# Taking the next block's row indices two hidden groups later in a Perceiver layer with routed experts

## The chip, the cores and the metric

The kernel runs on one core of one Trainium2 chip. The metric is the device time of one execution in microseconds (us), the median of several runs. TensorE (PE) does the matrix products, VectorE (DVE) and ScalarE (ACT) the elementwise work, GpSimd (POOL) issues the indirect transfers, and SyncE (SP) issues the weight loads.

## The reference

The layer is cross attention of 8 x 64 queries on 8 x 1601 context rows, a second attention whose value width is zero (so it adds nothing), and a mixture of 8 experts of which each of the 512 tokens takes 2:

```python
x = x + _L0_xattn_ref(_layernorm(x, axis=-1), ctx_768, ctx_768, ...)
x = x + _L0_attn_ref(...)      # HD - ROPE == 0: an output of zeros
x = x + _L0_ffn_ref(_layernorm(x, axis=-1), ...)

# _L0_ffn_ref, with E = 8 experts, D = 512, H = 2048, top_k = 2
logits = jnp.einsum('bsd,de->bse', x, router_w) + router_b
gating = jax.nn.softmax(jnp.where(keep, logits, NEG_INF), axis=-1)
h = jax.nn.relu(jnp.einsum('td,edh->eth', xf, w1) + b1[:, None, :])
y = jnp.einsum('eth,ehd->etd', h, w2) + b2[:, None, :]
out = jnp.einsum('etd,te->td', y, gf)
```

## The kernel before

All products are made in float32 from two parts of each operand, a high one in the matmul format and a low one (operand minus high part): three matmuls for one product (`three_pass`, L419 to L423). ACT makes the high parts, DVE subtracts to get the low parts.

The attention fills about the first 757 us. The expert stage comes after it and is the only one that the change touches. The tokens of each expert are put into blocks of up to 256 rows. A block with over 128 rows is wide, else narrow. With these inputs there are eight blocks, one for each expert, in the order narrow, narrow, wide, wide, narrow, narrow, wide, wide. Every engine walks the same loop over blocks with its own code, and only semaphores order them.

A narrow block `b` works on 128 rows in four groups `g` = 0 to 3 of 512 hidden columns each. On PE (`narrow_block`) the order written out is: `hidden_group(b, g)` (12 matmuls), then for g = 2 `find_rows(b + 1)` (8 small matmuls that turn the selection matrix of the next block into row numbers and gates, in PSUM bank 7), then the 12 matmuls of `outputs` of group g - 1, then `turn_hidden(b, g)` (4 transposes). After group 3 it is `turn_rows(b + 1, ...)`, 8 transposes of the next block's gathered rows `xg_raw`, which waits until both gathers of the next block have landed, and behind it the 12 matmuls of `outputs` of group 3, which wait for `h_lo` of group 3.

On DVE a narrow block takes for each group: the low part of w2 of this group (`w2_low_piece`, L1089, from g = 1 on), two halves of the relu (L1293), `h_lo` (L1298), and the low part of w1 of group g + 2 (L1081; for g = 2 and 3 that belongs to the next block). At g = 1 `rows_in_use(b)` and `select_next(b)` come ahead of the relu. At the end of the block come w2 of the next block's group 0, `no_rows`, and `gathered_low(b + 1)` (`xg_lo`, L1179).

`take_rows(b + 1)` (L1163, L1164) copies the row numbers to `idx_next`, adds the two parts of the gates into `gate_next`, and signals `idx_ready`. POOL waits for it in `gather_rows(b + 1)` and issues two indirect transfers (L647) of 128 rows of 2 KB each from `xn_scratch` to `xg_raw`; after these it waits for the gated outputs of block `b` and adds them to the output with two more (L662, `add_rows`). SP loads 1 MB pieces of w1 and w2 (L499, L504) in a fixed order, each when DVE has made the low part from the buffer that it overwrites. ACT makes the high part of w1 of group g + 2 (L791) before the relu of group g, so a late weight load delays that relu.

Of the kernel before, what the change touches and what calls it, by code (L numbers as in the profile page):

```python
# [38 lines left out]
def bass_perceiver_layer_kernel(nc, x, ctx_t, wq, bq_t, wk, bk_t, wv, bv_t, wo, bo, router_w, router_b,  # L39
# [11 lines left out]
    STEPS = HEADS // 2  # L51
    SCALE = float(HD) ** -0.5
    E, _, HID = w1.shape
    KT = (NK + P - 1) // P
    KLAST = NK - (KT - 1) * P
# [40 lines left out]
    with ExitStack() as stack:  # L96
# [288 lines left out]
        def h_cols(c):  # L385

            return slice(c % 2 * BLOCK, (c % 2 + 1) * BLOCK)
# [4 lines left out]
        def turned_bank(i):  # L392

            return 3 if i < 2 else 6
# [487 lines left out]
        def _(dve):  # L882
# [194 lines left out]
            def w1_low_piece(group, piece, b=0):  # L1077

                slot = group % 2
                dve.wait_ge(w1_high, pieces_done(b, group, piece))  # L1080
                nc.vector.tensor_tensor(w_lo[slot][:, 0, piece_of(piece), :], w_raw[slot][:, 0, piece_of(piece), :],  # L1081
                                        w_hi[slot][:, 0, piece_of(piece), :].bitcast(F32),
                                        ALU.subtract).then_inc(w1_split, 1)

            def w2_low_piece(group, piece, b=0):

                slot = group % 2
                dve.wait_ge(w2_high, pieces_done(b, group, piece))
                nc.vector.tensor_tensor(w_lo[slot][:, 1, piece_of(piece), :], w_raw[slot][:, 1, piece_of(piece), :],  # L1089
                                        w_hi[slot][:, 1, piece_of(piece), :].bitcast(F32),  # L1090
                                        ALU.subtract).then_inc(w2_split, 1)
# [57 lines left out]
            def select(b, ranks, first_rank, who_of):  # L1149


                nc.vector.tensor_copy(who[:], who_of)
                nc.vector.tensor_scalar(key_cur[:], ranks, first_rank, None, ALU.subtract).then_inc(key_set, 1)
                dve.wait_ge(key_set, b + 1)
                for t in range(TT):
                    last = nc.vector.tensor_scalar(sel[:, t, :], slot_no[:], key_cur[:, 0, t:t + 1], None, ALU.is_equal)
                last.then_inc(sel_ready, 1)

            def take_rows(b):

                dve.wait_ge(idx_product, b + 1)
                found = ps[:, 7, 0:4 * BT].rearrange("p (u i) -> p u i", i=4)
                nc.vector.tensor_copy(idx_next[:], found[:, :, 0])  # L1163
                nc.vector.tensor_reduce(gate_next[:], found[:, :, 1:3], AX.X, ALU.add).then_inc(idx_ready, 1)  # L1164

            def rows_in_use(b):


                dve.wait_ge(idx_ready, b + 1)
                for u in range(BT):  # L1170
                    dve.wait_ge(y_taken[u], y_taken_by(b))
                dve.wait_ge(rows_moved, 64 * b + 32)
                nc.vector.tensor_copy(idx_cur[:], idx_next[:])
                nc.vector.tensor_copy(gate_cur[:], gate_next[:]).then_inc(gate_set, 1)

            def gathered_low(b):
                for half in range(2):
                    dve.wait_ge(xg_high, 2 * b + half + 1)
                    nc.vector.tensor_tensor(xg_lo[:, 2 * half:2 * half + 2, :],  # L1179
                                            ps[:, 4 + half, :].rearrange("p (k s) -> p k s", k=2),  # L1180
                                            xg_hi[:, 2 * half:2 * half + 2, :].bitcast(F32), ALU.subtract
                                            ).then_inc(xg_low, 1)

            def gate_rows(b):

                dve.wait_ge(y_ready, BT * b + 2)
                dve.wait_ge(gate_set, b + 1)
                dve.wait_ge(rows_moved, rows_moved_by(b))
                nc.vector.tensor_scalar(y_gated[:, 1, :], ps[:, 1, :], gate_cur[:, 1:2], None, ALU.mult).then_inc(y_taken[1], 1)

            def no_rows(b):

                dve.wait_ge(rows_moved, rows_moved_by(b))
                nc.vector.memset(y_gated[:, 1, :], 0.0).then_inc(y_taken[1], 1)
# [51 lines left out]
            def select_next(b):  # L1246
                expert_next = dve.value_load(table[0:1, bass.ds(b + 1, 1)], min_val=0, max_val=E - 1)
                select(b + 1, rank_e[:, bass.ds(expert_next, 1), :], base[:, bass.ds(b + 1, 1)],
                       who_e[:, bass.ds(expert_next, 1), :, :])

            with dve.Fori(0, blocks) as b:
                expert = dve.value_load(table[0:1, bass.ds(b, 1)], min_val=0, max_val=E - 1)

                nc.vector.tensor_copy(b1_cur[:], b1_sb[:, bass.ds(expert, 1), :]).then_inc(b1_set, 1)
                is_wide = dve.value_load(wide[0:1, bass.ds(b, 1)], min_val=0, max_val=1)
                with dve.If(is_wide > 0):
                    for c in range(HT):
                        cols = h_cols(c)
                        dve.wait_ge(h_high, HT * b + c + 1)
                        nc.vector.tensor_tensor(h_lo[:, cols], h_f32[:, cols], h_hi[:, cols].bitcast(F32),  # L1260
                                                ALU.subtract).then_inc(h_split, 1)
                        g = (c - 1) // 4
                        if c % 4 == 1 and g > 0:
                            w1_low_piece(g + 1, 1, b)
                        elif c % 4 == 2:
                            w2_low_piece(g + 1, 0, b)
                        elif c % 4 == 3:
                            w2_low_piece(g + 1, 1, b)
                        elif c % 4 == 0 and c > 0:
                            w1_low_piece(g + 2, 0, b)  # L1270
                        if c == 4:
                            rows_in_use(b)
                            select_next(b)
                        if c == HT // 2:
                            take_rows(b + 1)
                    w1_low_piece(HG + 1, 0, b)
                    w1_low_piece(HG + 1, 1, b)
                    dve.sem_inc(h_relu, HG)
                    gathered_low(b + 1)
                    gate_rows(b)  # L1280
                with dve.Else():
                    for g in range(HG):
                        if g > 0:
                            for piece in range(PIECES):
                                w2_low_piece(g, piece, b)
                        if g == 1:
                            rows_in_use(b)
                            select_next(b)
                        dve.wait_ge(h_ready, HT * b + 4 * g + 4)
                        for h in (h_f32, h_hi):  # L1290
                            for i in range(2, 4):
                                cols = slice(i * P, (i + 1) * P)
                                last = nc.vector.tensor_scalar(h[:, cols], ps[:, turned_bank(i), cols],  # L1293
                                                               b1_cur[:, 0, 4 * g + i:4 * g + i + 1], 0.0, ALU.add, ALU.max)
                        last.then_inc(h_relu, 1)
                        dve.wait_ge(h_high, HT * b + 4 * g + 4)
                        dve.wait_ge(h_relu, HG * b + g + 1)
                        nc.vector.tensor_tensor(h_lo[:], h_f32[:], h_hi[:].bitcast(F32), ALU.subtract).then_inc(h_split, 4)  # L1298
                        if g == 1:
                            take_rows(b + 1)  # L1300
                        for piece in range(PIECES):
                            w1_low_piece(g + 2, piece, b)
                    for piece in range(PIECES):
                        w2_low_piece(HG, piece, b)
                    no_rows(b)
                    gathered_low(b + 1)
# [320 lines left out]
```

## Time and profile before

| | |
|---|---|
| median of 3 runs | 1211.13 us (1207.57 to 1212.09) |
| time of the profiled execution | 1207.57 us |
| its span, first to last instruction | 1205.8 us |
| busy in the span: PE, DVE, ACT, POOL | 91%, 77%, 58%, 39% |
| expert blocks (first hidden product to the end) | 845.2 to 1205.8 us |
| mean granted TensorE clock | 0.967 of full speed |

Spans are measured inside the profiled execution; 1.8 us of its time lie around the span. Busy shares are averages over stages that have different limits. Four narrow blocks are visible as four stretches of some 38 us, and the four wide blocks take some 49 us each.

### The profile page before, as it was taken

The numbers are of one execution on the slowest core, as the hardware profiler recorded it, in microseconds if no ns is written. First come the engines' busy times: TensorE is split into PE (matmuls) and PEld (weight loads), VectorE is DVE, ScalarE is ACT, GpSimd is POOL, SyncE is SP. The second block draws the span as 40 slices with busy tenths as digits, with TensorE's granted clock in tenths as the row PEclk, the third lists the DMA queues.
The fourth block names the chain that finished last, engine by engine and source line by source line (L and its number), as shares of the span: only waits on it lengthen the run. The fifth ranks groups of instructions, "written<-read, shape, count | busy, mean of one in ns | idle before, by whom it ended". The sixth has DMA issues, their size and how long they took to land.

```text
span 1205.8 us, 22592 instructions
## 1 busy us (share of the span) xinstructions
PE 1102.9 (91%) x7196; PEld 1014.9 (84%) x7197; DVE 926.9 (77%) x2049; ACT 694.9 (58%) x1387; POOL 474.2 (39%) x416
## 2 busy tenths in 40 slices
PE   4899999999999999999999999767887999788995
PEld 4799999999999999999999999644666987667895
DVE  6578888988888888889888888876776565876554
ACT  3456566565565665655656656441566665655654
POOL 6355656656556556556556552000121011121011
PEclk9899999999999999999999999975999999899998
DMA  5221121121221221211211210422777656776663
GB/s 182 96 73 57 47 71 42 59 71 39 62 71 39 62 59 50 62 52 58 62 51 59 62 42 2 152 105 59 256 244 233 206 173 231 233 247 193 199 191 96
DMA packets 78320, 131.11 MB, mean 109 GB/s; under 512 B 11336, under 2 KB 36040, under 8 KB 78288
## 3 DMA queue, kind: packets, MB, share of 16 engines
q1 hardware_dynamic: 74272, 120.73, 30.9%
q0 software_dynamic: 4016, 9.96, 3.7%
q8 instruction: 19, 0.31, 0.1%
q14 instruction: 13, 0.11, 0.0%
HBM read 123.34 MB, written 7.34 MB: 108 GB/s over the span
## 4 chain that ended last, share of the span: by engine, by line
PE 74%; DVE 11%; issue 5%; ACT 4%; DMA 3%; DVEq 1%; POOL 0%; ACTq 0%; SPq 0%; POOLq 0%
PE ps L421 17%; PE ps L423 16%; PE ps L422 16%; PE ps L1372 7%; PE ps L1424 7%; PE ps L1408 4%; PE ps L1409 3%; DMA w_raw<-in_w_dram 2%; DVE w_lo L1081 2%; DVE w_lo L1089 2%; DVE mx L1017 1%; DVE k_mix L939 1%; DVE pt_mix L1031 1%; ACT probs L749 1%; PE ps L1384 1%
## 5 line engine op out<-in xcount | busy, mean ns | idle before, releaser
L562 POOL TENSOR_TENSOR ctx_hi<-ctx_raw,no_query 128x1152 fp32r<-128x1152 f32 x64 | 143.0, 2234 | 290.5 <-PE ps L423 281.5
L939 DVE SCALAR_TENSOR_TENSOR k_mix<-ps,bk_sb,k_mix 64x384 fp32r<-64x384 f32 (+1 forms) x256 | 162.3, 634 | 82.2 <-ACT k_mix L709 77.9
L749 ACT ACTIVATE probs<-ps,negmax 128x1152 f32<-128x1152 f32 x64 | 78.3, 1223 | 200.9 <-DVE negmax L1020 200.9
L421 PE MATMUL ps<-wv_hi,ctx_hi 128*128 128x256 f32 (+1 forms) x624 | 181.9, 291 | 6.7 <-DVE k_mix L939 6.5
L566 POOL TENSOR_TENSOR ctx_lo<-ctx_raw,ctx_hi 128x1152 fp32r<-128x1152 f32 x64 | 179.7, 2807 | 5.0
L423 PE MATMUL ps<-wv_hi,ctx_lo 128*128 128x256 f32 (+1 forms) x624 | 175.8, 282 | 0.0
L422 PE MATMUL ps<-wv_lo,ctx_hi 128*128 128x256 f32 (+1 forms) x624 | 175.0, 280 | 0.0
L709 ACT ACTIVATE k_mix<-ps,bk_sb 64x384 fp32r<-64x384 f32 (+1 forms) x256 | 150.8, 589 | 24.1 <-PE ps L423 19.6
L1031 DVE TENSOR_TENSOR pt_mix<-ps,pt_mix 128x384 fp32r<-128x384 f32 (+1 forms) x256 | 142.1, 579 | 1.4 <-ACT pt_mix L760 1.4
L421 PE MATMUL ps<-ctx_hi,wk_hi 128*128 128x384 f32 (+1 forms) x384 | 133.4, 347 | 0.0
L423 PE MATMUL ps<-ctx_hi,wk_lo 128*128 128x384 f32 (+1 forms) x384 | 132.3, 345 | 0.0
L422 PE MATMUL ps<-ctx_lo,wk_hi 128*128 128x384 f32 (+1 forms) x384 | 132.1, 344 | 0.0
L1017 DVE TENSOR_REDUCE mx<-ps 128x1 f32<-128x384 f32 (+1 forms) x256 | 128.4, 562 | 0.6 <-issue 0.2
L714 ACT CAST v_mix<-ps 128x256 fp32r<-128x256 f32 (+1 forms) x208 | 77.6, 373 | 85.3 <-PE ps L423 83.4
L421 PEld LDWEIGHTS ps<-wv_hi,ctx_hi 128*128 128x128 f32 (+1 forms) x624 | 115.8, 186 | 9.1 <-DVE k_mix L939 8.1
L422 PEld LDWEIGHTS ps<-wv_lo,ctx_hi 128*128 128x128 f32 (+1 forms) x624 | 116.3, 186 | 0.3
L423 PEld LDWEIGHTS ps<-wv_hi,ctx_lo 128*128 128x128 f32 (+1 forms) x624 | 115.7, 185 | 0.0
L760 ACT CAST pt_mix<-ps 128x384 fp32r<-128x384 f32 (+1 forms) x256 | 111.5, 532 | 0.1
L1372 PEld LDWEIGHTS ps<-pt_mix,v_mix 128*128 128x128 f32 (+1 forms) x832 | 106.1, 188 | 2.1
L1372 PE MATMUL ps<-pt_mix,v_mix 128*128 128x256 f32 (+1 forms) x832 | 107.5, 279 | 0.0
L1424 PE MATMUL ps<-ident,probs 128*128 128x128 f32 (+1 forms) x832 | 101.4, 273 | 6.5 <-ACT probs L749 6.5
L421 PE MATMUL ps<-w_hi,h_hi 128*128 128x512 f32 x192 | 81.5, 425 | 27.1 <-DVE h_lo L1298 26.1
(216 smaller groups left out, 2565.4 us busy)
## 6 DMA issues: line engine op xcount, KB each, us to landing
w_raw<-in_w_dram SPq DMA_DIRECT2D x68, 1024.0 KB, 6.8
ctx_raw<-in_ctx_t_dram SPq DMA_DIRECT2D x48, 576.0 KB, 3.8
ctx_raw<-in_ctx_t_dram SPq DMA_DIRECT2D x16, 673.5 KB, 4.0
q_both<-q_scratch SPq DMA_DIRECT2D x14, 128.0 KB, 3.0
x<-in_x_dram SPq DMA_DIRECT2D x1, 1024.0 KB, 5.5
wq_raw<-in_wq_dram SPq DMA_DIRECT2D x1, 1024.0 KB, 7.8
q_scratch<-q_out SPq DMA_DIRECT2D x1, 1024.0 KB, 5.8
wo_raw<-in_wo_dram SPq DMA_DIRECT2D x1, 1024.0 KB, 5.1
```

What stands on the lines that cost most here:

```text
L421: pe.matmul(acc_ap, a_hi, b_hi, start=start, stop=False)
L422: pe.matmul(acc_ap, a_hi, b_lo, start=False, stop=False)
L423: return pe.matmul(acc_ap, a_lo, b_hi, start=False, stop=stop)
L562: nc.gpsimd.tensor_tensor(ctx_hi[slot][:, :, 0:n], ctx_raw[slot][:, :, 0:n], no_query[:].rearrange("p (o i) -> p o i", o=1).broadcast_to([ ...
L566: nc.gpsimd.tensor_tensor(ctx_lo[slot][:, :, 0:n], ctx_raw[slot][:, :, 0:n], ctx_hi[slot][:, :, 0:n].bitcast(F32), ALU.subtract).then_inc( ...
L709: last = nc.scalar.activation(k_mix[rows, 2 * a + i, KEY0[c]:KEY0[c] + m], ps[rows, bank, 0:m], ACT.Identity, bias=bk_sb[rows, a:a + 1])
L760: nc.scalar.copy(pt_mix[:, TILE0[c]:TILE0[c] + n, 0, :], ps[:, SCORE_BANK + c, 0:n * P].rearrange("p (t r) -> p t r", t=n)).then_inc(pt_hi ...
L939: last = nc.vector.scalar_tensor_tensor(out=k_mix[other, 2 * a + i, cols], in0=ps[rows, bank, 0:m], scalar=bk_sb[rows, a:a + 1], in1=k_mix ...
L1017: part = nc.vector.tensor_reduce(mx[:, c:c + 1], ps[:, SCORE_BANK + c, 0:KEYS[c]], AX.X, ALU.max)
L1031: nc.vector.tensor_tensor(pt_mix[:, TILE0[c]:TILE0[c] + m, 1, :], ps[:, SCORE_BANK + c, 0:m * P].rearrange("p (t r) -> p t r", t=m), pt_mi ...
L1372: last = pe.matmul(ps[:, PV_BANK, 0:2 * P], v_mix[0:r, t, s, :, :], pt_mix[0:r, t, :, :], start=(t == 0), stop=(t == KT - 1))
L1424: last = pe.transpose(ps[0:r, SCORE_BANK + c, i * P:(i + 1) * P], probs[:, key:key + r], ident[:])
```

## The change

On DVE, in the loop over the groups of a narrow block, `take_rows(b + 1)` moves from behind `h_lo` of group 1 to ahead of the wait for `h_ready` of group 3, that is behind the w2 low parts of group 3. The wide block keeps its place. No instruction is added or removed.

```diff
@@ -1286,6 +1286,8 @@
                         if g == 1:
                             rows_in_use(b)
                             select_next(b)
+                        if g == 3:
+                            take_rows(b + 1)
                         dve.wait_ge(h_ready, HT * b + 4 * g + 4)
                         for h in (h_f32, h_hi):
                             for i in range(2, 4):
@@ -1296,8 +1298,6 @@
                         dve.wait_ge(h_high, HT * b + 4 * g + 4)
                         dve.wait_ge(h_relu, HG * b + g + 1)
                         nc.vector.tensor_tensor(h_lo[:], h_f32[:], h_hi[:].bitcast(F32), ALU.subtract).then_inc(h_split, 4)
-                        if g == 1:
-                            take_rows(b + 1)
                         for piece in range(PIECES):
                             w1_low_piece(g + 2, piece, b)
                     for piece in range(PIECES):
```

## Rows read from the trace of the kernel before

**Rows 1.** The page, part 4: shares of the chain that ended last.
```profile
PE 74%; DVE 11%; issue 5%; ACT 4%; DMA 3%; DVEq 1%; POOL 0%; ACTq 0%; SPq 0%; POOLq 0%
```

**Rows 2.** Windows, the four narrow blocks: PE, PEld, DVE, ACT, POOL busy, PEclk, DMA share, GB/s.
```profile
845.20:882.51 37.31, 27.90 (x123) 21.30 (x121) 28.99 (x51) 23.25 (x39) 3.38 (x3) 0.93 0.71 251
882.51:920.38 37.87, 28.73 (x128) 22.23 (x128) 28.50 (x51) 23.37 (x39) 6.33 (x4) 0.95 0.78 249
1019.29:1057.46 38.17, 30.28 (x128) 23.42 (x129) 29.25 (x52) 23.25 (x39) 6.16 (x4) 0.91 0.72 237
1057.46:1095.09 37.63, 28.71 (x129) 22.16 (x129) 28.59 (x51) 23.26 (x39) 7.25 (x5) 0.95 0.79 251
```

**Rows 3.** Waits, 845 to 921 us: total us, times, longest us.
```profile
ACT w_hi L791 <- DMA w_raw<-in_w_dram: 16.4, 4, 5.7
```

**Rows 4.** Timeline of DVE, first narrow block: start, us, [idle before].
```profile
860.40 0.15 DVE L1163 CAST idx_next<-ps 128x2 uint32<-128x2 f32 x1
860.47 0.15 DVE L1164 TENSOR_REDUCE gate_next<-ps 128x2 f32<-128x4 f32 x1
...
865.08 0.60 DVE L1293 TENSOR_SCALAR h_f<-ps,b_cur 128x128 f32<-128x128 f32 x2
...
873.64 0.60 DVE L1293 TENSOR_SCALAR h_f<-ps,b_cur 128x128 f32<-128x128 f32 x2
...
881.42 0.48 DVE L1194 MEMSET y_gated<- 128x512 f32 x1
```

**Rows 5.** Timeline of PE, end of the first narrow block.
```profile
872.53 1.04 PE L1490 MATMUL ps<-ident,xg_raw 128*128 128x128 f32 x8
876.88 0.50 PE L421 MATMUL ps<-w_hi,h_hi 128*128 128x512 f32 x1 [3.31 <-DVE h_lo L1298]
...
882.51 0.50 PE L421 MATMUL ps<-w_hi,xg_hi 128*128 128x512 f32 x1 [1.02 <-DVE xg_lo L1179]
```

**Rows 6.** Timeline of POOL, first narrow block: the two gathers.
```profile
861.49 1.21 POOL L647 DMA_INDIRECT xg_raw<-xn_scratch,idx_next  x1 [16.04 <-DVE gate_next L1164]
863.00 1.92 POOL L647 DMA_INDIRECT xg_raw<-xn_scratch,idx_next  x1 [0.30 <-issue]
```

**Rows 7.** Line 647, 860 to 880 us: issue to landing.
```profile
DMA to landing us min/median/max: 4.4/4.4/4.5
```

**Rows 8.** Line 647 in a wide block, 945 to 955 us: issue durations, landing.
```profile
L647 POOL DMA_INDIRECT xg_raw<-xn_scratch,idx_next x2: 1082/1085/1088, 947.1 to 948.5; - x2
...
DMA to landing us min/median/max: 3.5/3.6/3.6
```

**Rows 9.** Timeline of ACT, first narrow block: the two waits for weights.
```profile
865.37 1.99 ACT L791 CAST w_hi<-w_raw 128x1024 fp32r<-128x1024 f32 x2 [5.73 <-DMA w_raw<-in_w_dram]
...
873.01 1.99 ACT L791 CAST w_hi<-w_raw 128x1024 fp32r<-128x1024 f32 x2 [2.25 <-DMA w_raw<-in_w_dram]
```

**Rows 10.** DMA queues, 857 to 866 us: packets, MB, share of 16 engines.
```profile
q1 hardware_dynamic: 1056, 2.10, 68.1%
q0 software_dynamic: 96, 0.33, 14.1%
```

**Rows 11.** Timeline of DVE: ahead of the group 3 relu, later narrow blocks.
```profile
910.96 0.60 DVE L1293 TENSOR_SCALAR h_f<-ps,b_cur 128x128 f32<-128x128 f32 x2
...
1045.72 2.35 DVE L1089 TENSOR_TENSOR w_lo<-w_raw,w_hi 128x1024 fp32r<-128x1024 f32 x2
...
1083.73 2.35 DVE L1089 TENSOR_TENSOR w_lo<-w_raw,w_hi 128x1024 fp32r<-128x1024 f32 x2
```

**Rows 12.** Windows at both levels of the clock; columns as in Rows 2.
```profile
869.24:872.10 2.86, 2.86 (x13) 2.31 (x14) 2.86 (x3) 1.53 (x3) 0.00 (x0) 1.00 1.04 396
878.00:881.00 3.00, 3.00 (x8) 2.32 (x7) 3.00 (x3) 0.89 (x2) 0.00 (x0) 0.50 1.02 380
1096.20:1099.20 3.00, 3.00 (x16) 3.00 (x16) 0.42 (x1) 0.84 (x2) 1.50 (x1) 0.50 0.88 269
```

**Rows 13.** Timeline of PE: 8 transposes of gathered rows after a wait.
```profile
835.97 1.97 PE L1490 MATMUL ps<-ident,xg_raw 128*128 128x128 f32 x8 [2.86 <-DMA xg_raw<-xn_scratch,idx_next]
```

## The prediction

> **What bounds the kernel now.** I read the page first, then the windows of the expert stage, the waits in it, and the timelines of DVE, PE, POOL and ACT through one narrow block. In the chain that ended last PE holds 74% of the span and POOL nothing [rows 1], so over the whole kernel the gathers cost nothing today. The narrow blocks are another matter than the mean: PE is busy for 28 to 30 of some 38 us in each of the four [rows 2], and at the end of the first it waits 3.31 us for `h_lo` [rows 5]; `h_lo` is late because ACT waits for weight loads, 16.4 us in four waits in the first two blocks [rows 3]. The end of a narrow block is to be read in the order of PE's program: the 8 transposes of the next block's rows at 872.53, an idle stretch until `h_lo` of group 3 at 876.88, 12 output matmuls, then 1.02 us for `xg_lo` and the next block at 882.51 [rows 5]. The transposes do not wait for the gathers, because these were issued at 861.49 and 863.00 [rows 6] and took 4.4 us to land [rows 7]: landed at 867.4, 5.1 us ahead of the transposes. That 5.1 us is the only slack the gathers have.
>
> **The take itself.** The two small instructions start at 860.40 and 0.07 us later, without idle time before them [rows 4]: at that spacing 0.14 us of DVE, and no wait for PE to be saved. Leaving group 1 they let the low parts of w1 and w2 behind them, and so the weight load that ACT waits for in group 3, come 0.14 us sooner. Arriving in group 3 they cost 0.14 us ahead of a relu after which DVE waits for ACT anyway (ACT's high part of w1 starts at 873.01 and takes 2 us before its own relu [rows 9]). These 0.14 us are in the gain below, not beside it.
>
> **Weight loads without the gather beside them.** From 857 to 866 us the weight queue moved 2.10 MB and the gather queue 0.33 MB [rows 10], at rates of 380 to 396 GB/s where the engines are full [rows 12]. If the gather no longer shares this stretch, the load for which ACT waits 5.73 us at 865.37 [rows 9] lands up to 0.33 / 0.39 = 0.85 us sooner. Everything behind it in group 2 on ACT and DVE moves with it, down to the end of the w2 low parts of group 3. The following load is issued behind the w2 low parts of group 2, which DVE ends just before 865.08 [rows 4] whatever ACT does, so the two gains do not add. I take 0.7 us; bounds 0 and 0.85.
>
> **The gathers late.** After the change the take starts where the relu of group 3 starts now, 873.64 us [rows 4], minus 0.7, so at 872.9. From the first copy to the second gather's issue is 863.00 - 860.40 = 2.6 us [rows 4, 6], and 4.4 to the landing: 7.0 us. It was measured under full weight traffic, and it will be again, since the next loads go out at this very time. Bound from below: in a wide block, with the DMA engines less busy, the issue starts are 1.4 us apart and the landing takes 3.6 us [rows 8], together about 6.1. So the gathers land at 879.9, while PE reached the transposes at 872.53. PE, which runs in order, then stands for over 7 us, and behind the transposes stand the outputs of group 3, although their `h_lo` is there by 876. The wait replaces the 3.3 us for `h_lo`, and goes on 3 us beyond it.
>
> **What PE has left after the landing.** 8 transposes and 12 matmuls. At full clock the transposes take 1.04 us [rows 5] and the matmuls 0.22 us each (13 in 2.86 us at clock 1.00), at half clock 1.97 us [rows 13] and 0.43 us each (about 7 in 3.00 us at 0.50) [rows 12]. So the rest is 1.1 + 2.8 = 3.9 us at 2.4 GHz and 2.0 + 5.1 = 7.1 us at 1.2 GHz. Now, an idle stretch of 3.3 us ahead of the outputs is followed by a low clock inside them [rows 5, 12], and transposes after a wait of 2.86 us ran low [rows 13]. After over 7 us idle I expect most of this rest to run low and take 6.0 us; bounds 3.9 and 7.1. The Trainium skill (TensorE: Matmul & The Clock Gate, section on HAM oscillation) describes such a loop, in which each wait for a transfer makes the next burst start at 1.2 GHz; taken literally for all 20 instructions it gives 7.1 where I take 6.0, which would be 4.4 us more over four blocks. The trace agrees with the direction.
>
> The gated output, `xg_hi` and `xg_lo` run beside the 12 matmuls: from the first half of the transposes ACT and DVE need some 2 us, less than the 2.8 to 5.1 of the outputs, so the next block starts when the outputs end, not behind `xg_lo` as now. `no_rows` waits for the same landing and stands at 881.42 today [rows 4], later than 879.9, so it costs nothing.
>
> **The sum.** Start of the take + 7.0 + 6.0 against the start of the next block:
> First narrow block: 873.64 - 0.7 + 13.0 = 885.9 against 882.51 [rows 5]: +3.4.
> Second: 910.96 [rows 11] - 0.7 + 13.0 = 923.3 against 920.38 [rows 2]: +2.9.
> Third: the two w2 low parts start at 1045.72 and take 2.27 as a pair (start to next start; 2.35 by their ends [rows 11]), so 1047.99 - 0.7 + 13.0 = 1060.3 against 1057.46 [rows 2]: +2.8.
> Fourth: 1083.73 + 2.27 = 1086.0 [rows 11], - 0.7 + 13.0 = 1098.3 against 1095.09 [rows 2]: +3.2.
> Together +12.3 us. Now the wide block behind the fourth starts with 3.0 us at half clock [rows 12], in which 1.5 us are lost; with the low stretch falling ahead of it I take 1.0 back. +11.3 us, on the profiled 1207.57 it gives 1218.9. That execution is the fastest of the three, 3.6 us under the median; on the median it is 1222.4, and I say 1222. The shifts add, because every later load and relu of a block hangs on that block's own start, and the wide blocks keep PE full.
>
> **Rivals.**
> (A) Stall real but small: the clock stays high or recovers at once, and the gathers land in the 6.1 us of a wide block. Per block the rest is 3.9 instead of 6.0 and the landing 0.9 sooner, so 3.0 less; but then `xg_lo` and the weight low parts bind the next start, which is where it is now minus up to 0.7. Sum between 0 and +4 us: 1211 to 1215. For it: nothing forbids 3.6 us. Against: the traffic at 873 to 880 is that of 861 to 867. The Trainium skill (DMA: Bandwidth & Descriptors, section on the anatomy of one DMA on the gpsimd path) gives 2.0 us plus bytes over 436 GB/s, about 2.6 us for 256 KB, as an estimate of this; by that the gathers would land 1.8 us sooner per block, 7 us in all, and the sum would be +4. The trace has 4.4 us beside weight loads and 3.6 in the wide block, so it does not agree here.
> (B) Faster: the gathers are what makes both weight waits of a block late, each by 0.33 MB, and moving them gives 1.6 us per block at both waits of [rows 9], -6.5 us in all: 1204.6. It decides only if the landing comes by 876.9, when `h_lo` is ready now; from a take at 872.9 that leaves 4.0 us for what takes 6.1 at best. Hence improbable.
> (C) Slower still: no gain on the weight loads and all at half clock, per block +0.7 and +1.1, 7 us in all on top of 11.3; or `rows_in_use` of the next block, which waits for the scatter of this one to have landed, becomes late because the outputs now end right at the next block's start. +16 to +19: 1227 to 1230.
> (D) The change does nothing: only if PE reached `turn_rows` later than the landing, against which stands 872.53 [rows 5].
>
> **How the numbers follow.** Forecast 0.70 (+6 to +15), A and D together 0.15, B 0.06, C 0.09. A measurement here can tell about 0.5%, 6 us, from no change. Slower by over 6 us: the forecast nearly whole and C, 0.79. Within: A and D, 0.15. Faster: 0.06. The range leaves out B and the low half of A below, and the end of C above: 1213 to 1229.
>
> **What would show it.** Right: in four narrow blocks PE idle some 7 us ahead of the transposes of line 1490, released by the gathers' transfer; the wait for `h_lo` before the outputs of group 3 gone; low clock in them; gathers issued some 12 us later, landing in 4.4 us; ACT's wait for the first of its two weight loads shorter by 0.7; blocks 40.5 to 41 us long when followed as above; wide blocks unchanged. Wrong: a landing under 4 us, a full clock in the outputs, or blocks still near 38 us with the wait for `h_lo` intact.

## The result, and the profile of the changed kernel

The changed kernel takes 1232.01 us (median of 4 runs, 1231.92 to 1232.31). The kernel before, run beside it, takes 1211.61 us (4 runs, 1207.57 to 1212.09). The ratio is 1.0176, 95% interval 1.0154 to 1.0199: slower by 20.4 us. The forecast was 1222 us with a range of 1213 to 1229, so the direction and the place of the loss came as forecast, the amount was nearly twice it, and the range ended 3 us short.

The profiled execution took 1231.88 us, its span is 1230.1 us against 1205.8: 24.3 us longer. (The profiled execution of before was the fastest of its kernel, hence more than 20.4.) The code has moved by two lines: L1295 and L1300 are what L1293 and L1298 were. The page, part 4, shares of the chain, answers to [rows 1]:

```profile
PE 75%; DVE 9%; DMA 6%; issue 4%; ACT 4%; DVEq 1%; POOL 0%; SPq 0%; ACTq 0%; POOLq 0%
```

The share of transfers doubled from 3% to 6%; 3% of 1230 us is 37 us, which points at the right place and sizes nothing. The windows of the expert stage size it. Columns as in [rows 2]; the third and sixth lines are the pairs of wide blocks:

```profile
844.60:888.34 43.74, 29.89 (x123) 23.27 (x122) 30.04 (x52) 22.79 (x38) 2.36 (x3) 0.82 0.76 260
888.34:932.22 43.88, 29.57 (x129) 23.32 (x128) 28.84 (x50) 23.48 (x39) 5.36 (x4) 0.84 0.68 216
932.22:1031.73 99.51, 96.00 (x610) 86.68 (x608) 55.77 (x90) 60.71 (x103) 10.93 (x9) 0.98 0.60 172
1031.73:1075.94 44.21, 29.34 (x129) 23.18 (x129) 30.12 (x53) 22.79 (x38) 5.18 (x4) 0.85 0.76 253
1075.94:1119.98 44.04, 29.52 (x129) 23.27 (x128) 28.84 (x50) 23.47 (x39) 5.37 (x4) 0.84 0.69 215
1119.98:1230.10 110.12, 96.01 (x609) 86.74 (x607) 56.84 (x91) 60.72 (x103) 13.99 (x10) 0.95 0.52 148
```

The first line here and in [rows 2] starts some 3 us into the first block. PE's first hidden product stands at 842.04 us before and at 841.55 after:

```profile
842.04 0.79 PE L421 MATMUL ps<-w_hi,xg_hi 128*128 128x512 f32 x1 [0.40 <-issue]
```

```profile
841.55 0.79 PE L421 MATMUL ps<-w_hi,xg_hi 128*128 128x512 f32 x1 [0.49 <-issue]
```

Counted from there the first block takes 46.79 us against 40.47. Against the kernel before the narrow blocks are 6.3, 6.0, 6.0 and 6.4 us longer, 24.8 in all with the fractions kept. The middle wide pair is 0.6 us longer (99.51 against 1019.29 - 920.38 = 98.91), the last 0.6 us shorter (110.12 against 1205.80 - 1095.09 = 110.71), and the stage starts 0.5 us sooner. So the whole loss is in the four narrow blocks, some 6.2 us in each where the prediction had 3.1. PE's busy time per block hardly rose, its idle time and its clock (0.82 to 0.85 against 0.91 to 0.95) did the rest.

The end of the first narrow block on PE, which answers to [rows 5]:

```profile
872.62 1.06 PE L1562 MATMUL ps<-ident,h_pre 128*128 128x128 f32 x4
882.38 1.97 PE L1490 MATMUL ps<-ident,xg_raw 128*128 128x128 f32 x8 [8.71 <-DMA xg_raw<-xn_scratch,idx_next]
884.00 0.78 PE L421 MATMUL ps<-w_hi,h_hi 128*128 128x512 f32 x1
...
888.34 0.39 PE L421 MATMUL ps<-w_hi,xg_hi 128*128 128x512 f32 x1
```

PE finishes group 3's own transposes (L1562), stands 8.71 us for the gathers, turns the rows at half speed (1.97 us for 8), and goes through the outputs straight into the next block. The other three idle stretches at this place are 9.93, 10.49 and 10.34 us. The clock ahead of the gathers' landing and in the rest behind it, same columns:

```profile
877.00:882.38 5.38, 0.00 (x0) 0.00 (x1) 3.80 (x4) 0.36 (x1) 0.00 (x0) 0.50 0.95 357
882.38:887.40 5.02, 5.02 (x16) 4.32 (x17) 2.04 (x4) 1.17 (x2) 0.00 (x0) 0.52 0.96 336
```

How the gathers got there, on DVE (the take; the zeroing of the gated output, which also waits for them), against [rows 4]:

```profile
873.03 0.15 DVE L1163 CAST idx_next<-ps 128x2 uint32<-128x2 f32 x1
...
882.50 0.48 DVE L1194 MEMSET y_gated<- 128x512 f32 x1 [1.70 <-DMA xg_raw<-xn_scratch,idx_next]
```

on POOL, against [rows 6]:

```profile
874.12 1.07 POOL L647 DMA_INDIRECT xg_raw<-xn_scratch,idx_next  x1 [29.26 <-DVE gate_next L1164]
875.49 1.03 POOL L647 DMA_INDIRECT xg_raw<-xn_scratch,idx_next  x1 [0.30 <-issue]
```

and from issue to landing of these two, against the 4.4 of [rows 7]:

```profile
DMA to landing us min/median/max: 5.2/6.0/6.8
```

The later of the two sets the end: 875.49 + 6.8 = 882.3. In the other narrow blocks the two landings take 5.3 and 6.4, 5.9 and 7.0, 5.1 and 6.9 us. Weight loads of 1 MB each (L504 is w2, L499 is w1) leave SP at the same moment:

```profile
873.28 0.37 SPq L504 DMA_DIRECT2D w_raw<-in_w_dram  x1
...
875.80 0.39 SPq L499 DMA_DIRECT2D w_raw<-in_w_dram  x1
```

In the kernel before the nearest loads had left 3.6 us and more ahead of the first gather of 861.49 [rows 6]:

```profile
857.25 0.37 SPq L504 DMA_DIRECT2D w_raw<-in_w_dram  x1
857.90 0.37 SPq L499 DMA_DIRECT2D w_raw<-in_w_dram  x1
```

Total waits from 845 to 1130 us, which takes in the four narrow blocks (us, times, longest):

```profile
PE ps L1490 <- DMA xg_raw<-xn_scratch,idx_next: 39.5, 4, 10.5
ACT w_hi L791 <- DMA w_raw<-in_w_dram: 32.2, 9, 5.7
PE ps L421 <- DVE h_lo L1300: 14.4, 12, 2.5
```

Before, the second line was 33.3 us in 8 and the third 26.1 us in 16: PE lost 39.5 us to the gathers and saved 11.7 us of waits for `h_lo`; the four waits that are gone are those of group 3.

Two things were open then. Is the landing long because of the loads that leave with it (the prediction took 4.4 us from a case in which they had left earlier), or do the gathers take 7 us at this place for another reason? And how much of the loss is the position of the transposes in PE's program and the low clock behind the idle stretch?

### The profile page after: what moved, and what is told of

Its sections match the earlier page's. It is cut to its first block, busy times and chain, and to the rows that moved or that the text cites. A ratio compares the mean times of both kernels' runs of the same rounds, so it can differ in the third digit from the quotient of the medians.

```text
span 1230.1 us, 22592 instructions
## 1 busy us (share of the span) xinstructions
PE 1106.0 (90%) x7196; PEld 1019.7 (83%) x7197; DVE 928.3 (75%) x2049; ACT 696.0 (57%) x1387; POOL 470.6 (38%) x416
## 4 chain that ended last, share of the span: by engine, by line
PE 75%; DVE 9%; DMA 6%; issue 4%; ACT 4%; DVEq 1%; POOL 0%; SPq 0%; ACTq 0%; POOLq 0%
PE ps L421 17%; PE ps L423 17%; PE ps L422 17%; PE ps L1372 7%; PE ps L1424 7%; PE ps L1408 4%; PE ps L1409 3%; DMA xg_raw<-xn_scratch,idx_next 3%; DMA w_raw<-in_w_dram 2%; DVE w_lo L1089 2%; DVE mx L1017 1%; DVE k_mix L939 1%; DVE w_lo L1081 1%; PE ps L1490 1%; DVE pt_mix L1031 1%
## 5 line engine op out<-in xcount | busy, mean ns | idle before, releaser
L647 POOL DMA_INDIRECT xg_raw<-xn_scratch,idx_next x18 | 19.6, 1088 | 231.1 <-DVE gate_next L1164 228.4
```

## The experiments

Each is given against the kernel before, unless said otherwise; the ratio is to runs of the kernel before on the same chip. These medians of the kernel before lie between 1209.27 and 1211.61 us, so a variant of the changed kernel can be set against it in two ways: by the times as they stand, or by how far each lies above the kernel before that ran beside it (20.4 us for the changed kernel). Lengths of blocks are counted in the profiled executions, from one block's first hidden product on PE to the next.

**The take in group 2, ahead of the relu.** One group sooner than in the change.

```diff
-                        if g == 1:      # behind h_lo
+                        if g == 2:      # ahead of dve.wait_ge(h_ready, ...)
                             take_rows(b + 1)
```

> Late take, but in group 2 instead of group 3 (same place in the group). Both theories of the 6.9 us landing (T1: the gathers share the DMA engines with the two weight loads issued at the same moment; T2: the landing is long late in a block for another reason, such as how GpSimd issues them) let the gathers land between 3.6 and 6.9 us after an issue at about 2.5 us behind the take, that is just before or just as TensorE reaches the transposes of the gathered rows, where it still has some 3 us of wait for h_lo in front of it. Time as before the change, 1207 to 1214 us. If moving the take costs something else than the late landing (the copies ahead of the relu, or the row numbers read late), it is over 1218 us.

Measured: 1213.37 us (10 runs, 1211.93 to 1218.28) against 1210.28; ratio 1.0034 (1.0017 to 1.0050), within the expected time, with landings at and above the upper end of what was expected. In the first narrow block, POOL's first gather and the two loads beside it:

```profile
867.65 1.07 POOL L647 DMA_INDIRECT xg_raw<-xn_scratch,idx_next  x1 [20.61 <-DVE gate_next L1164]
```

```profile
866.67 0.37 SPq L504 DMA_DIRECT2D w_raw<-in_w_dram  x1
867.33 0.58 SPq L499 DMA_DIRECT2D w_raw<-in_w_dram  x1
```

and the landing of the gathers:

```profile
DMA to landing us min/median/max: 7.0/7.1/7.3
```

Though the take is a whole group sooner, the gathers land just late (PE waits 2.02 us at the transposes, at 876.35), since the first leaves within 1 us of both loads. The collision costs the other side too: the w1 load of 867.33 takes 9.2 us where the same load took 7.1 in the kernel before, and ACT waits for it 4.13 us instead of the 2.25 of [rows 9]:

```profile
876.52 1.99 ACT L791 CAST w_hi<-w_raw 128x1024 fp32r<-128x1024 f32 x2 [4.13 <-DMA w_raw<-in_w_dram]
```

These 1.9 us more of waiting are what the block loses (42.35 us against 40.47). In the second narrow block the load takes 8.7 instead of 7.6 us and the block 38.96 instead of 37.87. The loss here goes with the load that the gathers delay, and not with the gathers' own landing.

**The take in group 3, ahead of the w2 low parts.** Same group as in the change, one piece of DVE work (some 2.3 us) sooner, and so ahead of the release of the next w2 load.

```diff
+                        if g == 3:
+                            take_rows(b + 1)
                         if g > 0:
                             for piece in range(PIECES):
                                 w2_low_piece(...)
```

> Take in group 3, but ahead of the two low parts of w2, 2.3 us sooner than in the changed kernel and ahead of the weight load that the second of them releases. T1 (traffic of loads issued at the same moment): the gathers go out with few bytes in front of them and land in 3.6 to 4.4 us instead of 6.9; with the 2.3 us that is about 5 us sooner per narrow block, which leaves a stall of 0 to 1.5 us a block: 1209 to 1217 us. T2 (long landing late in the block whatever the loads): only the 2.3 us come off, four times: 1221 to 1225 us.

Measured: 1219.51 us (4 runs); ratio 1.0076 (1.0049 to 1.0102), between the two expectations. The two gathers fare differently in one and the same block. POOL issues them at 872.20 and 873.71, SP a load just behind the second:

```profile
873.71 1.02 POOL L647 DMA_INDIRECT xg_raw<-xn_scratch,idx_next  x1 [0.30 <-issue]
```

```profile
873.77 0.37 SPq L504 DMA_DIRECT2D w_raw<-in_w_dram  x1
```

```profile
DMA to landing us min/median/max: 3.6/4.8/6.0
```

The first lands in 3.6 us, the second in 6.0; in the other blocks 3.6 and 7.0, 3.7 and 6.0, 3.5 and 6.6. So neither theory holds for both gathers: the one that goes out 1.6 us ahead of the next load is as quick as in the wide block [rows 8], the one with which a load leaves is slow, and the later one decides.

**The changed kernel with the loads held back.** In group 3 SP waits for the gathers' landing before it issues the w2 load.

```diff
+                    if g == HG - 1:
+                        sp.wait_ge(rows_moved, rows_moved_by(b))
                     load_w2(...)
```

> The changed kernel, with SyncE holding back the w2 load of group 3 and all that follow until the next block's gathers have landed. T1: the gathers have the engines to themselves and land in about 3.6 us instead of 6.9, so each narrow block is some 3 us shorter, unless the held weight loads then come late for the next block: 1217 to 1223 us. T2: landing still near 6.9 us, time 1230 us or more.

Measured: 1220.49 us (4 runs); ratio 1.0079 (1.0055 to 1.0103), 11.5 us under the changed kernel, or 10.2 by the distances from the kernel before (10.2 and 20.4). The landing (this edit moves the lines by two more):

```profile
DMA to landing us min/median/max: 3.4/3.5/3.6
```

```profile
866.81 0.37 SPq L499 DMA_DIRECT2D w_raw<-in_w_dram  x1
...
880.71 0.37 SPq L504 DMA_DIRECT2D w_raw<-in_w_dram  x1
```

```profile
880.60 1.97 PE L1492 MATMUL ps<-ident,xg_raw 128*128 128x128 f32 x8 [7.00 <-DMA xg_raw<-xn_scratch,idx_next]
```

The program is the same but for SP's wait, the place is the same, and without the loads each gather lands in 3.4 to 3.6 us in all four blocks, instead of 5.1 to 7.0. That settles that the loads lengthen the landing. The stall is then 7.00 us, near the "over 7" of the prediction, and the four blocks are 11.8 us longer than before for a forecast of 12.3. Part of that is luck: the landing is 0.9 us shorter than the 4.4 of the sum, and the gain of 0.7 us that the sum took off isn't there.

**The changed kernel with outputs first.** PE does the outputs of group 3 ahead of the transposes of the next block's rows, so that ready work does not stand behind the wait.

```diff
-                turn_rows(b + 1, rows_moved_by(b))
                 for i in range(4):
                     outputs(...)
+                turn_rows(b + 1, rows_moved_by(b))
```

> The changed kernel, with TensorE doing the 12 output matmuls of group 3 ahead of the 8 transposes instead of behind them. If the cost of the late landing is that TensorE, in order, holds back work that is ready: the outputs run in the wait, and after the landing only the transposes and the high and low parts are left, about 3.2 us instead of 6.0, so some 2.8 us less per narrow block: 1219 to 1223 us; the landing itself stays near 6.9 us. If the block's end is set by the landing and the work of ScalarE and VectorE behind it alone, 1230 us or more.

Measured: 1225.16 us (4 runs, 1217.48 to 1228.84); ratio 1.0102 (1.0054 to 1.0150), less gain than expected.

```profile
886.00 1.65 PE L1490 MATMUL ps<-ident,xg_raw 128*128 128x128 f32 x8 [2.59 <-DMA xg_raw<-xn_scratch,idx_next]
888.20 0.79 PE L421 MATMUL ps<-w_hi,xg_hi 128*128 128x512 f32 x1 [0.55 <-DVE xg_lo L1179]
```

In this block the second gather took 8.1 us, so the transposes start only at 886.00, and with the outputs out of the way the next block still waits for the split of the rows (`xg_lo`). The later gather lands in 8.1, 6.8, 7.9 and 6.7 us in the four blocks. Together they are 9.4 us shorter than in the changed kernel, near the expected four times 2.8, but the wide block behind the second is 2.6 us longer than there (51.66 against 49.10). By the medians the order on PE accounts for 5.5 to 6.9 us of the 20, and runs that spread over 11 us don't say it more closely; the rest of the cost is the landing itself, which now binds directly.

**The control: the kernel before with outputs first.** The same swap without the late take.

> Control for the reordering of TensorE: the kernel before, with the 12 output matmuls ahead of the transposes. The transposes and the high and low parts then come behind the outputs instead of in the idle time, some 1 to 1.5 us more per narrow block: 1213 to 1217 us. Set against the same order with the late take (1225.2 us), the rest, 8 to 12 us, is what the late landing costs when TensorE holds no ready work back.

Measured: 1211.53 us (10 runs); ratio 1.0024 (1.0004 to 1.0043), under the expected 1213.

```profile
883.07 0.50 PE L421 MATMUL ps<-w_hi,xg_hi 128*128 128x512 f32 x1 [0.96 <-DVE xg_lo L1179]
```

The first block takes 41.49 us against 40.47, as the transposes now come last. So the order costs a little where the gathers are early, and gains 5.5 to 6.9 us only where they are late. With this order on both sides the late take costs 12.6 to 13.6 us, somewhat more than the expected 8 to 12.

**The changed kernel with PE kept at work.** 32 extra matmuls on operands that are there anyway, into a spare PSUM bank, ahead of the transposes; their result is not used.

```diff
+                for _ in range(32):
+                    pe.matmul(ps[:, 4, :], xg_hi[:, 0, 0:P], xg_hi[:, 0:2, :]...)
                 turn_rows(b + 1, rows_moved_by(b))
```

> The changed kernel with 32 extra matmuls of 512 columns (their result is overwritten) on TensorE between the last transposes of the hidden group and the wait for the gathers. They fill about 7 of the 8.7 to 10.5 us of idle time. If the 6.0 us between landing and next block hold about 2 us of low clock, and nothing else is late there, the clock stays at 2.4 GHz, this stretch shrinks to 3.9 to 4.3 us and the kernel gains 6 to 8 us: 1224 to 1226 us. If the next block's start is in truth bound by the high and low parts of the gathered rows, the clock rises but the time stays at 1230 to 1232 us.

Measured: 1222.53 us (4 runs, 1221.14 to 1228.66) against 1209.27; ratio 1.0123 (1.0079 to 1.0168). That is 9.5 us under the changed kernel by the times as they stand, 1.5 us more than expected, and 7.1 by the distances from the kernel before (13.3 and 20.4), within the expected 6 to 8. Windows from the start of the 8 transposes to the next block, first and third narrow block:

```profile
882.66:887.63 4.97, 4.97 (x20) 4.37 (x21) 2.04 (x4) 1.17 (x2) 0.00 (x0) 0.72 0.93 336
1065.82:1069.50 3.68, 3.68 (x20) 3.18 (x21) 1.95 (x4) 1.07 (x2) 0.00 (x0) 1.00 0.84 294
```

and the same of the changed kernel's third:

```profile
1069.85:1075.94 6.09, 6.09 (x21) 5.16 (x21) 2.04 (x4) 1.17 (x2) 0.00 (x0) 0.58 0.93 333
```

Over the four blocks the rest behind the landing is 4.97, 3.70, 3.68 and 3.69 us here (from the starts of the transposes to the next block), 16.0 together, and 5.96, 6.41, 6.09 and 6.36 in the changed kernel, 24.8 together. The difference, 8.8 us, is what the half clock costs there; it lies between the 7.1 and the 9.5 of the medians.

**The changed kernel with small loads.** Inside the loop each weight load moves 64 KB instead of 1 MB (the products use stale weights), so little other traffic is left beside the gathers. The w2 load is cut in the same way as the w1 load shown.

```diff
+                if not isinstance(e, int):
+                    sp.dma_start(w_raw[slot][:, 0, 0, 0:P], src[:, 0, 0:P])...
+                    return
```

> The changed kernel with every weight load of the block loop cut to 64 KB of its 1 MB (so the experts compute with stale weights; only times are read). T1: with the traffic gone the second gather lands in 3.4 to 3.7 us in narrow blocks, as where loads were held back. If instead something other than the loads' bytes stretches it (their issue, the order of queues), it stays above 5 us. The waits of ScalarE for weights shrink too, so the total falls below the kernel before, to some 1180 to 1205 us.

Measured (one run): 1208.62 us. The landing came as expected, the total did not:

```profile
DMA to landing us min/median/max: 3.4/3.7/4.0
```

```profile
879.27 1.97 PE L1496 MATMUL ps<-ident,xg_raw 128*128 128x128 f32 x8 [7.49 <-DMA xg_raw<-xn_scratch,idx_next]
```

Even with the loads' bytes all but gone PE stands 7.49 us at this place. From take to landing 6.5 us go by (872.73 to 879.27), and PE reaches the transposes about 1 us before the take. This stall belongs to the place of the take, not to the loads. The total missed the expected 1180 to 1205 us: the four narrow blocks (41.26, 37.79, 37.75 and 39.22 us) gain 22.9 us on the changed kernel, but they keep a stall of 7.4 to 7.6 us each and are 1.9 us longer in all than those of the kernel before.

**The take in group 2, behind `h_lo`.** The place inside the group is that of the kernel before.

```diff
-                        if g == 1:
+                        if g == 2:
                             take_rows(b + 1)
```

> Take in group 2, but behind h_lo, 3.5 to 4 us later than in the first experiment. The gathers then go out 4 to 6 us behind the two loads in flight, as in the kernel before (4.4 us), not at the same moment (6.6 to 7.3 us). If a gather lands soon after the loads issued ahead of it have landed, whatever its own issue, both take 4 to 5 us here and land at nearly the same time as with the earlier take: some 1 to 2 us after TensorE reaches the transposes, within its wait for h_lo: 1210 to 1217 us. If landing is a fixed 6.6 to 7.3 us from group 2 on, the stall is 3 us longer per block: over 1220 us.

Measured: 1206.57 us (10 runs, 1205.49 to 1208.38) against 1209.27; ratio 0.9981 (0.9967 to 0.9996): 2 to 3 us faster than the kernel before, by little more than this can tell, and 3 us under the expected range.

```profile
868.92 0.15 DVE L1163 CAST idx_next<-ps 128x2 uint32<-128x2 f32 x1
```

```profile
875.93 1.97 PE L1490 MATMUL ps<-ident,xg_raw 128*128 128x128 f32 x8 [3.39 <-DMA xg_raw<-xn_scratch,idx_next]
...
882.73 0.50 PE L421 MATMUL ps<-w_hi,xg_hi 128*128 128x512 f32 x1 [0.20 <-DVE xg_lo L1179]
```

The loads left at 865.02 and 865.68, over 4 us ahead of the first gather, and the gathers land in 4.5 and 4.4 us (3.5 to 4.4 in the other narrow blocks). PE's wait of 3.39 us at the transposes takes the place of the wait for `h_lo` of [rows 5], and the first block takes 40.42 us against 40.47. So a landing 3.39 us behind PE's arrival at the transposes costs nothing here. Counted from the block's first product the take is 3.7 us later than in the experiment ahead of the relu (26.6 against 22.9) and the second gather lands only 1.0 us later, in 4.4 us instead of 7.3; the w1 load is not held up (7.5 us against 9.2).

**The w1 loads one group sooner.** Not about the take: SP's fixed order puts each w1 load behind the wait for the w2 low parts of the group before, though its buffer is free earlier. Here the first one is issued ahead of the loop, and each w1 load waits for w1's own split of the next group alone.

```diff
+            sp.wait_ge(w1_split, PIECES)
+            load_w1(first_expert, 2, 0)
...
-                    sp.wait_ge(w1_split, pieces_done(b, g, PIECES - 1))
-                    load_w1(owner_next, (g + 2) % HG, g % 2)
+                    sp.wait_ge(w1_split, pieces_done(b, g + 1, PIECES - 1))
+                    load_w1(expert if g + 3 < HG else expert_next, (g + 3) % HG, (g + 1) % 2)
```

> The kernel before, with each w1 load of the block loop issued one group sooner, as soon as the buffer it overwrites has been read, instead of behind the w2 load of the group before it. In narrow blocks VectorE frees that buffer about 3 us sooner than the load is issued now. If the two weight waits of ScalarE (16.4 us in two narrow blocks) are what sets the length of a narrow block, each block is 1 to 3 us shorter: 1198 to 1206 us. If VectorE's own work sets it, as the take that did not come sooner suggests (it starts at the same place in the block with and without a gather beside the loads), the waits shrink and the time stays within 3 us of the kernel before.

Measured: 1196.02 us (6 runs, 1192.35 to 1199.58) against 1210.71; ratio 0.9876 (0.9851 to 0.9900), 14.7 us faster than the kernel before, 2 us under the expected range, and the best version of the study. The wait of ACT for weights, 845 to 1130 us, L794 being the old L791:

```profile
ACT w_hi L794 <- DMA w_raw<-in_w_dram: 4.2, 8, 0.7
```

```profile
879.05 0.80 PE L421 MATMUL ps<-w_hi,xg_hi 128*128 128x512 f32 x1 [2.59 <-DVE xg_lo L1182]
```

4.2 us of waits instead of 33.3, and the first block takes 37.25 us instead of 40.47. The take stands where it stood before. In the profiled execution one wide block, that behind the second narrow one, is 3.3 us longer (52.59 against 49.25), which takes back a part of the gain; its cause was not followed.

**Both.** The w1 loads sooner and the take in group 2 behind `h_lo`.

```diff
-                        if g == 1:
+                        if g == 2:      # on top of the experiment before
                             take_rows(b + 1)
```

> Both the w1 loads one group sooner and the take in group 2 behind h_lo. If the gain of the latter (2.7 us) comes from the gathers leaving the stretch in which ScalarE waits for w1, it is gone or halved here; if it is the same 2 to 3 us, it adds to whatever the earlier loads bring. But the gathers may land later, since the loads then run at another time: a gather that goes out at the moment of a load takes 5 to 7 us, and then the next block waits up to 2 us.

Measured: 1210.15 us (12 runs, 1204.70 to 1211.90); ratio 0.9987 (0.9971 to 1.0002). All of the gain is gone again:

```profile
PE ps L1493 <- DMA xg_raw<-xn_scratch,idx_next: 25.3, 4, 6.7
```

The w1 load now leaves in the same instant as the second gather. POOL and SP in the first narrow block:

```profile
871.45 1.92 POOL L650 DMA_INDIRECT xg_raw<-xn_scratch,idx_next  x1 [0.30 <-issue]
```

```profile
871.50 0.37 SPq L499 DMA_DIRECT2D w_raw<-in_w_dram  x1
```

This gather lands in 7.3 us (6.8 to 7.6 in the other narrow blocks), and PE waits 25.3 us for them at the transposes. With the loads sooner and the take where it was before, the second gathers collide as well (5.9 to 7.2 us), but so early that nothing waits: the kernel with rearranged loads wants the take early.

## Why the prediction was right in direction and too small in amount

**What bounds, and where it would go: right, but for the slack.** The take moved the gathers past the point at which PE needs them; PE waited for the transfer ahead of the transposes in all four narrow blocks; the wait for `h_lo` ahead of group 3's outputs is gone (16 waits became 12); `rows_in_use` did not become late; the next block starts straight behind the outputs. The 5.1 us between landing and transposes was called the only slack of the gathers, and it was not: PE waits another 3.3 us for `h_lo` behind the transposes, and the take in group 2 behind `h_lo` lands inside that wait at no cost.

**The landing: the term that failed most.** It was put at 4.4 us, "measured under full weight traffic, and it will be again, since the next loads go out at this very time". The busy share of the DMA engines was taken for the condition that matters. In [rows 10] the engines were full, but the loads had left 3.6 us and more ahead of the gathers. In the changed kernel a load leaves 0.8 us ahead of the first gather and another 0.3 us behind the second, and the second gather lands in 6.8 us (6.4 to 7.0 elsewhere): +2.4 us in the first block. Holding the loads back gives 3.4 to 3.6 us, which shows it. [rows 7, 8] gave the landing with quieter engines (3.6) and with loads some way under way (4.4); neither is a gather that leaves with a load, so the upper bound of this term, which I had set at 4.4 itself, should have lain well above it.

**The gain on the weight load: didn't come.** 0.7 us per block were taken off (bounds 0 and 0.85). ACT's wait for w1 after the change:

```profile
864.75 1.99 ACT L791 CAST w_hi<-w_raw 128x1024 fp32r<-128x1024 f32 x2 [5.21 <-DMA w_raw<-in_w_dram]
```

It ends 23.20 us behind the block's first product (864.75 - 841.55) and ended 23.33 behind it before (865.37 - 842.04, [rows 9]); the load lands in 7.4 us in both. The take starts 31.48 us behind the first product (873.03 - 841.55), the relu that it precedes started at 31.60 (873.64 - 842.04, [rows 4]): 0.12 us sooner, no more than the 0.14 us that the two instructions of the take leave behind. In the other three blocks it is 0.0 to 0.3 us sooner. In the sum the gather's bytes delayed the load by their share of the engines' rate, but a gather that leaves in the middle of a load did not delay that load. Rival C had this half right. The landing (2.0 to 2.6 us more than the sum had) and this missing gain (0.4 to 0.7 us) make nearly all of the 3 us per block between forecast and result.

**Take to second issue, and the rest behind the landing: right.** 2.46 us (873.03 to 875.49) for a forecast of 2.6; 5.96 us from the transposes to the next block for 6.0, at clocks of 0.52 as the rows of half clock said. The four rests, 5.96 to 6.41 us, lie between the bounds of 3.9 and 7.1, and the experiment with extra matmuls measured 3.68 to 3.70 at full clock. The prediction's own rows give that, 1.04 + 12 x 0.22 = 3.68; its 3.9 was rounded up on the way. By the Trainium skill (TensorE: Matmul & The Clock Gate, section on HAM oscillation) each wait for a transfer, in a kernel like the one described there, makes the next burst start low. The traces agree for the waits of 8.71 to 10.49 us, with the clock back at full 0.9 us before the next block in the first case (matmuls 0.23 us apart again from 887.42), so that not all 20 instructions run low.

**`no_rows`, no cost: right in effect.** It does wait, 1.70 us, since the gathers land at 882.3 and not 879.9, but nothing that binds stands behind it.

**1.0 us back in the wide block: came, and went elsewhere.** The wide block behind the fourth narrow one, before and after:

```profile
1095.09:1145.49 50.40, 48.66 (x305) 44.13 (x305) 27.86 (x46) 30.02 (x51) 4.67 (x5) 0.97 0.62 193
```

```profile
1119.98:1169.09 49.11, 47.33 (x305) 42.61 (x304) 27.18 (x44) 30.71 (x52) 5.57 (x5) 1.00 0.57 156
```

It is 1.3 us shorter, at full clock. But the second wide block of each pair is 0.7 us longer, at a lower clock than before (0.97 against 1.00, 0.90 against 0.94), so the wide blocks together gave nothing.

**The sum.** Four times 6.2 us, 24.8, in place of 12.3, on the spans; the medians show 20.4 because the profiled execution of before was 4.0 us under its median. The part of the gap that hung on the range: the upper end had held "no gain on the loads" and "all at half clock", but no longer landing, so it ended at 1229.

**The rival that the skill's rule carried.** Trainium skill, DMA: Bandwidth & Descriptors, section on the anatomy of one DMA on the gpsimd path: some 2.6 us for 256 KB, as an estimate. No gather here landed in under 3.3 us from the start of its issue, and with the loads cut to 64 KB none in under 3.4; the issue on POOL, which is part of this time, lasts 1.0 us or more by itself. The same page's section on queues, rings and completion order says that each engine takes turns among its queues packet by packet. The traces show only the outcome (3.4 to 3.6 us with the loads held back, up to 8.1 with one); how the packets alternate on an engine no run here shows.

**What stays open.** Why the gather is slow only when it leaves with a load and not when the load is 4 us under way, at the same full engines, was not separated further. The landings hint at it. The later gather of the changed kernel lands shortly before the w1 load that left with it: at 882.3 us against 883.1 in the first block, at 925.7 against 927.4, 1069.8 against 1070.7 and 1113.6 against 1114.4 in the others. With the take in group 2 ahead of the relu it is 876.3 against 876.5. In the kernel before the w1 load that was under way landed at 865.3, ahead of both gathers. So what counts may be how much of a load is still to come when the gather goes out; no run varied that alone.

## What to carry to other kernels

A transfer that is moved has to be priced at the place to which it goes: look at which other transfers are issued just ahead of it and together with it, not at the busy share of the engines where it was. Look also at what it does to them. In an in-order program count from the landing everything that stands behind the wait, at half clock where the wait is as long as here (8.7 to 10.5 us). And where an engine waits for loads in each round, look at the order in which they are issued before touching the small transfers beside them: here that was worth 14.7 us, and a later take was worth 2 to 3 at best.

## What the runs showed of the hardware

- The landing of a 256 KB indirect gather on GpSimd's queue, from the start of its issue: 3.3 to 3.7 us with no weight load leaving near it (3.9 and 4.1 in one wide block of the changed kernel), and 3.5 to 3.7 for the first gathers of the run with the take ahead of the w2 low parts, with a load 1.6 us behind; 3.4 to 4.0 with the loads cut to 64 KB; 4.3 to 4.6 in the narrow blocks of the kernel before, with two 1 MB loads that had left some 4 us ahead; 3.8 to 5.4 for the first gathers of the last experiment, with a load 2.8 us ahead and one 1.6 us behind; 5.0 to 8.1 where a load leaves between 1.7 us ahead of it and 0.7 us behind it.
- The load in its turn: one whose middle the gathers met took 7.4 us with them and 7.4 without; one that left 0.3 us ahead of the first gather took 9.2 instead of 7.1, in the second narrow block 8.7 instead of 7.6, and the blocks were longer by as much.
- The clock in the rest behind a wait of 9 to 10 us: 0.55 to 0.58 in the windows of the later blocks, 0.52 in most of the first. The four rests take 24.8 us in all where four at full clock take 14.8 (four times 3.69).
